# Macaron block, 16-head attention: the causal mask of the diagonal score maxima moved from TensorE to VectorE

### What is the reference?

```python
x = x + 0.5 * ffn(layernorm(x))          # 2 layers of windowed attention and MLP
x = x + attn(layernorm(x))               # the 16-head stage
x = x + 0.5 * ffn(layernorm(x))

# attn: b=1, t=2048, H=16, HD=8; q and k have 8 + 64 channels, v has 8
scores = jnp.einsum('bhqd,bhkd->bhqk', q, k) * scale
causal = jnp.triu(jnp.full((t, t), -jnp.inf), k=1)
attn = jax.nn.softmax(scores + causal, axis=-1)
ctx = jnp.einsum('bhqk,bhkd->bhqd', attn, v_c)
```

### Which lines change?

The two masking products of a diagonal block and their operands `half_id` and `cmask` are gone, and with them the GpSimd work that made `half_id`. The maximum of a diagonal block is taken by `tensor_tensor_reduce`, which adds a mask from SBUF to the block in PSUM, writes the sum to one of four junk buffers and delivers its maximum; each one waits for the instruction four such blocks earlier. The mask (128x512, fp32, zeros but for the last 128 columns) is loaded from DRAM at the start of the stage on the GpSimd queue. The planner's cost of an A event loses 0.1 us for diagonal blocks, which can shift the order of events.

```diff
--- before.py
+++ after.py
@@ -152,8 +152,7 @@
         s_b_keep = sem("b_keep")
         s_tables = sem("tables")
         s_stk_zero = sem("stk_zero")
-        s_half_zero = sem("half_zero")
-        s_half_id = sem("half_id")
+        s_past_in = sem("past_in")
         s_v_one = sem("v_one")
         s_wqk_scaled = sem("wqk_scaled")
 
@@ -171,12 +170,11 @@
         qks = sb("qks", [P, DEPTH, 2, DH])
         ident = sb("ident", [P, P])
         identb = sb("identb", [P, P], bf16)
-        half_id = sb("half_id", [P, 2, P], bf16)
         shift = sb("shift", [P, 2, P])
 
 
-        masks = sb("masks", [P, 5, P], bf16)
-        wmask, cmask = masks[:, 0:3], masks[:, 3:5]
+        masks = sb("masks", [P, 3, P], bf16)
+        wmask = masks[:, 0:3]
         nhalf = sb("nhalf", [P, 32])
         bd = sb("bd", [P, 4 * P])
         stat = sb("stat", [P, T, 6])
@@ -242,7 +240,7 @@
         bdw = spare[:, 0:8 * P].rearrange("p (n c) -> p n c", n=8)
         bdu = spare[:, 8 * P:9 * P]
         bdm = spare[:, 14 * P:15 * P]
-        mask_in = spare[:, 9 * P:14 * P].rearrange("p (n c) -> p n c", n=5)
+        mask_in = spare[:, 9 * P:12 * P].rearrange("p (n c) -> p n c", n=3)
         yT = spare[:, 0:2 * G * P].rearrange("p (n c) -> p n c", n=2)
         at[0] = 0
         stacks = view([P, 2, 2, MH // 4, NTOK], bf16)
@@ -260,6 +258,8 @@
         mnt = view([P, G * 2 * MH])
         nb = view([P, 2, G, SW])
         stk = view([P, 2, G, MH, 8, HD], bf16)
+        past = view([P, 512])
+        junk = view([P, 4, 512])
 
         at[0] = shared
         mpart = view([P, MH, T, 4])
@@ -355,7 +355,7 @@
                     ev = free[0]
                 t = can[ev]
                 if ev == "A":
-                    end = issue(t, 0.025 + a_width[na] * PER + (0.1 if a_units[na][3] == a_units[na][1] // 4 else 0.0), (a_units[na][2] % 2,), 64)
+                    end = issue(t, 0.025 + a_width[na] * PER, (a_units[na][2] % 2,), 64)
                     dve = max(dve, end) + 0.12 + 0.001045 * a_width[na]
                     ring[rings % len(RING)] = dve + SEM
                     rings += 1
@@ -557,16 +557,10 @@
             ln_rstd(2 * NG - 1, NG - 1)
 
             pool.wait_ge(s_mla_free, 1)
+            pool.dma_start(past[:], I["c_past"]).then_inc(s_past_in, 16)
             pool.dma_start(wqk[:, 0, :], I["m_qn"].partition_broadcast(P)).then_inc(s_wqk_in, 16)
             pool.dma_start(wqk[:, 1, :], I["m_kn"].partition_broadcast(P)).then_inc(s_wqk_in, 16)
             nc.gpsimd.memset(stk[:].bitcast(f32), 0.0).then_inc(s_stk_zero, 1)
-            nc.gpsimd.memset(half_id[:], 0.0).then_inc(s_half_zero, 1)
-            pool.wait_ge(s_half_zero, 1)
-            for par in range(2):
-                rows, other = slice(64 * par, 64 * par + 64), 1 - par
-                nc.gpsimd.tensor_copy(half_id[rows, par, :], identb[rows, :]).then_inc(s_half_id, 1)
-                nc.gpsimd.tensor_copy(half_id[rows, other, 64 * other:64 * other + 64], identb[rows, 64 * par:64 * par + 64]).then_inc(s_half_id, 1)
-            pool.wait_ge(s_half_id, 4)
             pool.wait_ge(s_stk_zero, 1)
             nc.gpsimd.memset(stk[:, 1, :, :, MS, 0:3], 1.0).then_inc(s_stk_zero, 1)
             for g in range(NG):
@@ -1151,12 +1145,22 @@
                     normalise(g + 1)
                 k_stack_ev(g)
 
+            diag = []
             for ev, n in sched:
                 if ev == "A":
                     ch, k, h, c = a_units[n]
                     w = min(512, P * (k + 1) - 512 * c)
                     dve.wait_ge(s_a_score, n + 1)
-                    ve.tensor_reduce(mpart[:, 4 * CH[ch][0] + h, k, c:c + 1], psum[ring_bank[ev, n]][:, 0:w], AX.X, ALU.max).then_inc(s_a_max, 1)
+                    dst, src = mpart[:, 4 * CH[ch][0] + h, k, c:c + 1], psum[ring_bank[ev, n]][:, 0:w]
+                    if c == k // 4:
+                        if n == 0:
+                            dve.wait_ge(s_past_in, 16)
+                        diag.append(n)
+                        if len(diag) > 4:
+                            dve.wait_ge(s_a_max, diag[-5] + 1)
+                        ve.tensor_tensor_reduce(junk[:, len(diag) % 4, 0:w], src, past[:, 512 - w:512], 1.0, -3.0e38, ALU.add, ALU.max, accum_out=dst).then_inc(s_a_max, 1)
+                    else:
+                        ve.tensor_reduce(dst, src, AX.X, ALU.max).then_inc(s_a_max, 1)
                 elif ev == "P":
                     g, q = CH[n]
                     dve.wait_ge(s_a_max, a_last[n] + 1)
@@ -1464,14 +1468,8 @@
                     ch, k, h, c = a_units[n]
                     c0, rows = (4 * CH[ch][0] + h) // 2, slice(64 * (h % 2), 64 * (h % 2) + 64)
                     w = min(512, P * (k + 1) - 512 * c)
-                    diag = c == k // 4
-                    if n == 0:
-                        pe.wait_ge(s_half_id, 4)
                     ins = te.matmul(bank[:, 0:w], qst[c0][rows, k * P:(k + 1) * P], kst[c0][rows, 512 * c:512 * c + w],
-                                    start=True, stop=not diag, skip_group_check=True)
-                    if diag:
-                        te.matmul(bank[:, w - P:w], half_id[rows, 0, :], cmask[rows, 0, :], start=False, stop=False, skip_group_check=True)
-                        ins = te.matmul(bank[:, w - 64:w], half_id[rows, 1, :], cmask[rows, 0, 0:64], start=False, stop=True, skip_group_check=True)
+                                    start=True, stop=True, skip_group_check=True)
                     ins.then_inc(s_a_score, 1)
                 elif ev == "M":
 
@@ -1539,8 +1537,8 @@
     first = (k < WIN) & (k <= q)
     BIG = np.float32(-1e30)
     a = np.arange(P)
-    by_query, by_key = a[None, :] <= a[:, None] % WIN, a[:, None] % WIN + WIN <= a[None, :]
-    c["c_masks"] = np.stack([np.where(m, np.float32(0), BIG) for m in (even, odd, first, by_query, by_key)], 1)
+    c["c_masks"] = np.stack([np.where(m, np.float32(0), BIG) for m in (even, odd, first)], 1)
+    c["c_past"] = np.concatenate([np.zeros((P, 3 * P), np.float32), np.where(a[None, :] <= a[:, None], np.float32(0), BIG)], 1)
     c["c_bdmask"] = (a[:, None] // 8 == a[None, :] // 8).astype(np.float32)
     half = np.arange(0, DH, 2, dtype=np.float32)
     inv = (1.0 / np.float32(10000.0) ** (half / np.float32(DH))).astype(np.float32)
```

### Where does the old version spend its time?

How to read it: one execution, slowest core, us unless ns; L and a number is a source line. 1 busy time by engine, 2 the same in 40 slices (tenths; PEclk the granted TensorE clock), 3 DMA queues, 4 the chain that set the end, 5 groups by cost and what they waited for, 6 DMA issues and landing times. The chain is left out here.

```text
span 1379.4 us, 27452 instructions
## 1 busy us (share of the span) xinstructions
PE 1216.6 (88%) x9402; PEld 724.9 (53%) x9402; DVE 1158.1 (84%) x2278; ACT 987.3 (72%) x2679; POOL 633.0 (46%) x785
## 2 busy tenths in 40 slices
PE   3999998999996568999999999985899989899988
PEld 1667665767663343333333333421576766667665
DVE  7999987999975777889888899832799987999985
ACT  2889864998852754557886788873699983789872
POOL 4767635676723311111022002245776752767651
PEclk9999999999998866889998999995899999999999
DMA  7000000000000000000000001000000000000001
GB/s 223 1 2 2 1 1 1 2 2 1 1 1 4 1 1 1 2 2 1 2 2 2 1 2 37 29 2 1 1 2 1 1 2 1 1 1 1 2 1 31
DMA packets 12112, 12.90 MB, mean 9 GB/s; under 512 B 3133, under 2 KB 11175, under 8 KB 11719
## 3 DMA queue, kind: packets, MB, share of 16 engines
q1 hardware_dynamic: 11911, 11.02, 2.5%
q0 software_dynamic: 64, 0.13, 0.1%
HBM read 9.90 MB, written 1.05 MB: 8 GB/s over the span
## 5 line engine op out<-in xcount | busy, mean ns | idle before, releaser
L1159 DVE TENSOR_REDUCE arena<-banks 128x1 f32<-128x512 f32 (+3 forms) x640 | 342.8, 603 | 42.8 <-PE banks L1470 22.4
L844 ACT ACTIVATE arena<-banks 128x512 f32<-128x512 f32 (+3 forms) x640 | 292.3, 539 | 101.9 <-PE banks L1492 101.3
L1470 PE MATMUL banks<-arena 64*128 64x512 bf16 (+3 forms) x640 | 184.0, 376 | 7.6 <-DVE arena L1159 4.9
L519 POOL TENSOR_TENSOR arena<-arena,nhalf 128x16 f32<-128x16 f32 x64 | 187.4, 2928 | 5.3
L659 ACT ACTIVATE arena<-banks,arena 128x128 f32<-128x128 f32 x512 | 180.2, 378 | 12.3 <-DVE arena L929 10.6
L1492 PE MATMUL banks<-arena 64*128 64x512 bf16 (+3 forms) x640 | 169.9, 370 | 16.1 <-DMA arena<-arena 9.4
L596 POOL TENSOR_SCALAR_AFFINE_SELECT arena<-arena 128x128 f32<-128x128 f32 x256 | 70.2, 294 | 241.3 <-ACT arena L844 237.8
L512 POOL TENSOR_TENSOR arena<-arena 128x512 f32<-128x512 f32 x64 | 81.9, 1280 | 188.2 <-DVE arena L902 188.2
L1508 PE MATMUL banks<-arena 128*16 128x512 f32 (+3 forms) x1280 | 156.5, 562 | 11.7 <-POOL arena L596 11.2
L1214 PEld LDWEIGHTS banks<-arena 128*128 128x128 f32 x1024 | 138.6, 196 | 4.8
L1214 PE MATMUL banks<-arena 128*128 128x128 f32 x1024 | 139.1, 279 | 0.0
(11 more groups left out here) (174 smaller groups left out, 2465.9 us busy)
## 6 DMA issues: line engine op xcount, KB each, us to landing
arena<-c_rot SPq DMA_DIRECT2D x1, 2048.0 KB, 8.6
wqkv<-L_ffn_wqkv SPq DMA_DIRECT2D x2, 768.0 KB, 6.8
arena<-c_rot SPq DMA_DIRECT2D x1, 1536.0 KB, 8.6
xm<-L_attn_x SPq DMA_DIRECT2D x2, 512.0 KB, 4.7
arena<-arena SPq DMA_DIRECT2D x64, 3.0 KB
out<-xm SPq DMA_DIRECT2D x4, 256.0 KB, 2.3
w<-L_ffn_w SPq DMA_DIRECT2D x2, 341.0 KB
arena<-c_rot SPq DMA_DIRECT2D x1, 512.0 KB, 6.0
```

Source lines behind the costliest of these rows:

```text
L519: nc.gpsimd.tensor_tensor(rn[:, i % 2], ss[:, i % 2], nhalf[:, 0:16], ALU.pow).then_inc(s_qk_rnorm, 1)
L844: sc.activation(pb[:, n % 8, 0:w], psum[psB[n % 3]][:, 0:w], ACT.Exp).then_inc(s_b_exp, 1)
L1159: ve.tensor_reduce(mpart[:, 4 * CH[ch][0] + h, k, c:c + 1], psum[ring_bank[ev, n]][:, 0:w], AX.X, ALU.max).then_inc(s_a_max, 1)
L1470: ins = te.matmul(bank[:, 0:w], qst[c0][rows, k * P:(k + 1) * P], kst[c0][rows, 512 * c:512 * c + w], start=True, stop=not diag, skip_grou ...
```

### How long did it take before?

| | us |
|---|---|
| median of three runs | 1381.48 (1378.46 to 1387.56) |
| the profiled execution | 1381.57 |
| its span | 1379.4 |
| TensorE busy (matmuls) | 1216.6 (88%) |
| VectorE busy | 1158.1 (84%) |
| ScalarE busy | 987.3 (72%) |
| GpSimd busy | 633.0 (46%) |

### What happened to the run time?

Change in run time: -0.33%.

The kernel after takes 1378.26 us (median of 20 runs, 1375.33 to 1380.18), the kernel before beside it 1381.22 (20 runs, 1378.34 to 1387.89). The ratio is 0.9967, 95% interval 0.9953 to 0.9980: a small gain of 3 us by the medians, 4.6 by the ratio. The runs of the kernel before fall into two groups with nothing between them, 12 from 1378.34 to 1381.48 and 8 from 1386.26 to 1387.89 us, while all 20 of the kernel after lie in one; against the median of the lower group, 1380.5, the gain is 2.2 us, and the rest is that the upper group is absent.

The account below looks back on a forecast made before the run. The prediction took VectorE, fed by an in-order TensorE, to set the pace up to about 900 us. It summed 8 us added less 15 us won to -7 us, from 1381.5 to about 1374 us, range 1352 to 1400.

Parts of the forecast that it names:

- VectorE, fed by an in-order TensorE, sets the pace up to about 900: In the passes until the maxima end, VectorE was taken as the pacing engine, busy 44.59 of the 50 us from 650.
- VectorE gets back its idle time behind the masking products, 15 us: At VectorE's maxima, removing the masking products returns 5.5, 7.9 and 0.6 us of waits plus a little, counted as 15 us.
- The second operand and the written result should be free: In VectorE's fused instruction, these add nothing: a 512-column maximum takes 683 ns, an addition reading PSUM and SBUF 684.
- 30 ns each, 8 us: On VectorE, delivering the accumulated value may lengthen each of the 256 fused instructions by a guessed 30 ns, 8 us.
- The way to a slower kernel: On VectorE, 120 ns more at 256 places, 31 us less 15 won, gives 1397 us; slower by over 1% had 0.25.

### Why was the prediction right, and which of its steps failed?

The change is worth 3 us by the medians (1381.22 to 1378.26; ratio 0.9967, 0.9953 to 0.9980), where 7 us was forecast (1374) with a range of 1352 to 1400. Direction and range held, and the outcome lies within 1%, which had been given slightly less chance (0.37) than a gain over 1% (0.38). The sum behind it did not hold, and that it came near is in part luck: its two terms, 15 us won and 8 us lost, were both several times too large and have opposite signs.

**The main cause, as measured.** The change relieves TensorE of work that the passes hardly waited for. At the full granted clock a turn, from one group of four 512-column exponentials to the next, takes 2.40 us before (median of 99 turns) and 2.38 after (93 turns), and still 2.38 with 98 us taken from VectorE's plain maxima (94 turns). What is left is small and has three parts. The masking products alone, left out with the plain maxima and the old order kept, were worth 2.0 us (1378.29 beside 1380.30, ratio 0.9977, 0.9963 to 0.9991). The fused instruction gave back 1.3 us in the old order (1378.29 to 1379.60) and 2.4 in the new (1375.84 to 1378.26). The planner's changed order of events was worth 1.3 us by the medians (1379.60 to 1378.26), 3 us by the ratios (0.9990 and 0.9967). As ratios 0.23 - 0.13 + 0.23 = 0.33%; that this meets the measured ratio is no test of the parts, because they are the steps of one chain of kernels from before to after. Each difference between two ratios carries some 0.2%, so the first part alone is clear of the noise by a measured interval, the order barely, the fused instruction not, and without the new order the change was no gain that could be told from noise (0.9990, 0.9976 to 1.0003).

**"VectorE, fed by an in-order TensorE, sets the pace up to about 900": this failed.** With 98 us taken from VectorE's plain maxima the kernel after went down by only 11.8 us, to 1366.43, and VectorE's idle time before those maxima went from 26.6 to 84.8 us. Over most of the passes the loop of scores, exponentials and V products on ScalarE and TensorE sets the pace. ScalarE's timeline before, first beside pass A and then with pass A over and VectorE idle:

```profile
583.79 2.06 ACT L844 ACTIVATE arena<-banks 128x512 f32<-128x512 f32 x4 [0.31 <-PE banks L1492]
586.16 2.07 ACT L844 ACTIVATE arena<-banks 128x512 f32<-128x512 f32 x4 [0.31 <-PE banks L1492]
588.58 2.06 ACT L844 ACTIVATE arena<-banks 128x512 f32<-128x512 f32 x4 [0.35 <-PE banks L1492]
590.99 1.57 ACT L844 ACTIVATE arena<-banks 128x512 f32<-128x512 f32 x3 [0.35 <-PE banks L1492]
...
918.79 2.06 ACT L844 ACTIVATE arena<-banks 128x512 f32<-128x512 f32 x4 [0.31 <-PE banks L1492]
921.16 2.07 ACT L844 ACTIVATE arena<-banks 128x512 f32<-128x512 f32 x4 [0.31 <-PE banks L1492]
923.54 2.06 ACT L844 ACTIVATE arena<-banks 128x512 f32<-128x512 f32 x4 [0.31 <-PE banks L1492]
```

Four exponentials take 2.06 us, then ScalarE waits 0.31 us for the next score, which TensorE issues behind the V products. The turn is 2.37 to 2.38 us at 918, with no maxima at all, and 2.37 to 2.42 us at 584, with score products, masking products and maxima in the same time. After the change, in the same stretch:

```profile
584.76 2.07 ACT L838 ACTIVATE arena<-banks 128x512 f32<-128x512 f32 x4 [0.31 <-PE banks L1490]
587.14 2.06 ACT L838 ACTIVATE arena<-banks 128x512 f32<-128x512 f32 x4 [0.31 <-PE banks L1490]
589.51 2.07 ACT L838 ACTIVATE arena<-banks 128x512 f32<-128x512 f32 x4 [0.31 <-PE banks L1490]
```

2.38, 2.37: the same turn as where the exponentials and V products are alone. With the masking products some turns were longer by 0.04 us, and that is all that this stretch could give. That TensorE's V products are what ScalarE waits out is read from the traces and not shown; with half of the columns of each V product left out the time stayed at 1377.51 us, but the granted clock fell from 0.941 to 0.904, so this does not refute it either.

**"VectorE gets back its idle time behind the masking products, 15 us": this is the term that was mis-sized.** The idle time was read from rows whose releaser was the masking product: 5.5 us at 128 columns, 7.9 at 256, 0.6 at 512 (the row of 384 columns, 4.1 us, was not counted). With the products gone and nothing else changed, VectorE was idle before its maxima for 42.7 us where it had been for 42.8, and the same waits ended with the score product. The whole kernel won 2.0 us. The releaser is the last instruction of what was waited for, and need not be the cause of the wait.

**"The second operand and the written result should be free": right.** The fused instruction takes 682 ns where the plain maximum takes 683. **"30 ns each, 8 us" for the accumulated value: too much.** It is read by an instruction of its own of 83 ns, which overlaps its neighbours; the measured difference was 1.3 us (1378.29 to 1379.60 in the old order) and 2.4 us (1375.84 to 1378.26 in the new), 5 to 9 ns for each of the 256 on average, at the edge of the noise. Even this is no price of the instruction. With the plain maximum put back in the kernel after, the profiled executions keep step up to the 520th of the 640 exponentials (370.1 us into the passes in both) and part only at the end, where the granted clock from 900 us is 0.76 with the fused instruction and 0.89 without.

Beside the masking products the same instruction cost 5.3 us (1380.30 to 1385.62), so the two changes are not additive. There too the traces show steps and no steady cost: 3 us by the 80th exponential, where the granted clock from 550 us was 0.80 for 0.86, and 4 us behind the 520th, with 0.81 for 0.87 from 900. Over the runs the time goes with the granted clock as well: on average 0.938 for the kernel at 1385.62 us, and, of the 29 runs of the kernel before beside it, 0.936 for the eight from 1383.2 to 1386.2 and 0.940 for the others. What makes the low stretches longer was not tried, so that they are the cause stays likely and not shown.

**The order of events was left out of the sum.** The diff takes 0.1 us from the planner's cost of a diagonal block, and the prediction gave it no price; with the 0.1 put back the kernel took 1379.60 us in place of 1378.26 (ratios 0.9990 and 0.9967), so that it is about as large as the other terms. In the profiled executions the new order wins 6 us by the 360th exponential, which starts 275.5 us into the passes in the old order and 269.3 in the new, and loses most of it towards the end (451.7 and 451.1 us at the last exponential). The granted clock differs at both places (in the ten us from 750 0.50 before and in the old order, 0.89 after; in the ten from 910 1.00 and 0.70), the one helping and the other hurting; these are single executions, and why the order changes the clock was not tried.

**The way to a slower kernel, 120 ns more for each fused maximum,** did not occur: 83 ns were added as busy time and 5 to 9 ns as time, on average, with the products gone.

### What carries over to other kernels?

An idle stretch that ends with a certain instruction is not idle time that this instruction costs: look for a stretch of the same trace in which it is absent (here the end of the passes, 2.37 us a turn with no maxima) and see whether the loop gets shorter. Where a program is ordered by a planner, a changed cost in the planner is a change of its own and has to be priced and tried by itself. An accumulator output on VectorE adds an instruction to the page and 83 ns of busy time, but it overlaps, so its busy time is no price. Where two kernels differ by a few us, compare where equal work starts in the two traces: a cost of the instruction grows steadily, while here the difference came in steps, at stretches of lower granted clock.

### What did the runs show of the hardware?

The fused addition and maximum over 128x512 in fp32, one operand in PSUM and one in SBUF, with its sum written to SBUF, took 682 ns, the plain maximum from PSUM 683; behind each came a read of the accumulator of 83 ns, started 0.61 us after the maximum and at the same time as the next one. TensorE with less to do was not faster: with half of each V product left out the granted clock fell from 0.941 to 0.904 of full speed on average, between its levels of 1.2 and 2.4 GHz, and the time stayed within 1 us of the kernel with all of them (1377.51 and 1378.26 us); one execution in ten was granted 0.648 and took 1609 us.
